# Sixteen-head attention with an MLP behind it: output projections moved into the last batch, norms of the MLP run a pair ahead, four channel chunks added before the mean

## The diff under test

The output projections of the first two pairs run on TensorE during the last batch of the attention, one group in each quad, one chunk behind each head's share of transposes; DVE adds them to X there. Of the other four groups two run before the first MLP pair and two inside it. The norm of MLP pair t + 1 runs during MLP pair t, its first group in the middle of the first product, its second around the second product. In all norms of this layer DVE adds the four chunks to one first, so that a mean is one matmul. In the query stage means and variances of pair t + 1 stand between the two projections of pair t, and ACT takes both logarithms before both exponentials.

```diff
+class FoldedNorm(Norm):
+
+
+    def signals(self, folds):
+        self.folds = folds
+        return self
+
+    def dve_fold(self, dve, src, i):
+        s = self.s2
+        dve.tensor_tensor(s[:, 0:2], src[:, 0:2], src[:, 2:4], ALU.add).then_inc(self.folds.sem, 1)
+        dve.wait_ge(self.folds.sem, self.folds.at(i, 2 * self.nth - 1))
+        dve.tensor_tensor(s[:, 2], s[:, 0], s[:, 1], ALU.add).then_inc(self.folds.sem, 1)
+
+    def pe_mean(self, pe, i):
+        pe.wait_ge(self.folds.sem, self.folds.at(i, 2 * self.nth))
+        pe.matmul(self.mean_ps, self.core.mean_w, self.s2[:, 2], start=True, stop=True).then_inc(self.mu.sem, 1)
+
+    def dve_fold_squares(self, dve, i):
+        s = self.s2
+        dve.wait_ge(self.sq.sem, self.sq.at(i, self.nth))
+        dve.tensor_tensor(s[:, 0:2], s[:, 0:2], s[:, 2:4], ALU.add).then_inc(self.folds.sem, 1)
+        dve.wait_ge(self.folds.sem, self.folds.at(i, 3 + 2 * self.nth))
+        dve.tensor_tensor(s[:, 0], s[:, 0], s[:, 1], ALU.add).then_inc(self.folds.sem, 1)
+
+    def pe_var(self, pe, i):
+        pe.wait_ge(self.folds.sem, self.folds.at(i, 4 + 2 * self.nth))
+        pe.matmul(self.var_ps, self.core.mean_w, self.s2[:, 0], start=True, stop=True).then_inc(self.var.sem, 1)
...
-    norms = [Norm(core, told, u, 0, 2 * u, 2 * u + 1).memory(r) for u in range(2)]
+    folds = s("folds", 8)
+    norms = [FoldedNorm(core, told, u, 0, 2 * u, 2 * u + 1).memory(r).signals(folds) for u in range(2)]
...
-        def statistics(t):
-            for u in range(2):
-                pe.wait_ge(norms[u].nrm.sem, norms[u].nrm.at(t))
-                norms[u].pe_mean(pe, lambda c: X[:, c, bass.ds(t * (2 * N) + u * N, N)], t)
+        def means(t):
+            for u in range(2):
+                norms[u].pe_mean(pe, t)
+
+        def variances(t):
             for u in range(2):
                 norms[u].pe_var(pe, t)
 
-        def queries(t, first):
-            for u in range(2):
-                if not first:
-                    pe.wait_ge(q_ready.sem, q_ready.at(t, 4 * u - 4))
-                pe.wait_ge(q_normed.sem, q_normed.at(t, 4 * u + 4))
-                project(pe, core, 2 + u, Wq, lambda k: yq[u][:, k, :]).then_inc(q_sum.sem, 1)
-
-        statistics(0)
-        statistics(1)
-        queries(0, True)
+        def queries(t, u, first):
+            if not first:
+                pe.wait_ge(q_ready.sem, q_ready.at(t, 4 * u - 4))
+            pe.wait_ge(q_normed.sem, q_normed.at(t, 4 * u + 4))
+            project(pe, core, 2 + u, Wq, lambda k: yq[u][:, k, :]).then_inc(q_sum.sem, 1)
+
+        def queries_and_next(t, first):
+            means(t + 1)
+            queries(t, 0, first)
+            variances(t + 1)
+            queries(t, 1, first)
+
+        means(0)
+        variances(0)
+        queries_and_next(0, True)
         with pe.Fori(1, pairs - 1) as t:
-            statistics(t + 1)
-            queries(t, False)
-        queries(pairs - 1, False)
+            queries_and_next(t, False)
+        for u in range(2):
+            queries(pairs - 1, u, False)
         pe.wait_ge(q_ready.sem, q_ready.at(pairs))
...
+        def output_part(i, c):
+
+            if c % 2 == 0:
+                if i == 0:
+                    pe.wait_ge(v_ready.sem, v_ready.at(TURNS - 1, 6))
+                else:
+                    pe.wait_ge(residual_added.sem, residual_added.at(0, 4 * i - 2 + c))
+            for k in range(C):
+                mm = pe.matmul(part(3, c), Wo[:, k, c * P:(c + 1) * P], qT[:, k, i * N:(i + 1) * N], start=k == 0,
+                               stop=k == C - 1)
+            if c % 2:
+                mm.then_inc(out_sum.sem, 1)
...
+                if q < QUADS and last and u:
+                    output_part(q - 4, n)
                 if there(q - 1, first):
                     transposes(t, q - 1, n, first)
...
-        pe.wait_ge(attention_ready.sem, attention_ready.at(TURNS))
-
-
-        def output(t):
-
-            for u in range(2):
-                pe.wait_ge(hidden_ready.sem, hidden_ready.at(t))
-                pe.wait_ge(residual_added.sem, residual_added.at(t))
-                project(pe, core, 2 + u, Wo,
-                        lambda k: qT[:, k, bass.ds(t * (2 * N) + u * N, N)]).then_inc(out_sum.sem, 1)
-
-        def behind_it(t, more):
-
-            for u in range(2):
-                pe.wait_ge(residual_added.sem, residual_added.at(t, 4 * u + 4))
-                pe.wait_ge(mlp_added.sem, mlp_added.at(t))
-                norms[u].pe_mean(pe, lambda c: X[:, c, bass.ds(t * (2 * N) + u * N, N)], t + behind)
-            for u in range(2):
-                norms[u].pe_var(pe, t + behind)
-            if more:
-                for u in range(2):
-
-                    pe.wait_ge(hidden_ready.sem, hidden_ready.at(t))
-                    pe.wait_ge(residual_added.sem, residual_added.at(t, 4 * u + 4))
-                    project(pe, core, 2 + u, Wo,
-                            lambda k: qT[:, k, bass.ds(t * (2 * N) + 2 * N + u * N, N)]).then_inc(out_sum.sem, 1)
+        def output(t, u):
+
+            project(pe, core, 2 + u, Wo, lambda k: qT[:, k, bass.ds(t * (2 * N) + u * N, N)]).then_inc(out_sum.sem, 2)
+
+        def mlp(t, first, outputs, ahead):
+
             for q in range(8):
                 u = q // 4
                 if q == 0:
                     pe.wait_ge(fc_in.sem, fc_in.at(1))
-                if q < 2:
-
-                    pe.wait_ge(residual_added.sem, residual_added.at(t + 1 if more else t, 4 * q + 4))
                 if q % 4 == 0:
                     pe.wait_ge(norm_ready.sem, norm_ready.at(t, 4 * u + 4))
-                if q >= 2:
+                if q < 2:
+
+                    pe.wait_ge(residual_added.sem, residual_added.at(2 if first else 3, 4 * q + 4))
+                if q >= 2 or not first:
                     pe.wait_ge(hidden_ready.sem, hidden_ready.at(t, 4 * (q - 1)))
                 for m in range(4):
                     j = (q % 4) * 4 + m
...
                         mm = pe.matmul(part(2 + q % 2, m), fc[:, k, j * P:(j + 1) * P], norms[u].yc[:, k, :],
                                        start=k == 0, stop=k == C - 1)
                 mm.then_inc(fc_sum.sem, 1)
+                if q == 3:
+                    if not first:
+                        pe.wait_ge(mlp_added.sem, mlp_added.at(t, -4))
+                    if ahead:
+                        norms[0].pe_mean(pe, t + behind + 1)
+                if q == 5 and ahead:
+                    norms[0].pe_var(pe, t + behind + 1)
+            if outputs:
+                pe.wait_ge(hidden_ready.sem, hidden_ready.at(t, 28))
+                output(t + 3, 0)
+            if not first:
+                pe.wait_ge(mlp_added.sem, mlp_added.at(t))
+            if ahead:
+                norms[1].pe_mean(pe, t + behind + 1)
             pe.wait_ge(proj_in.sem, proj_in.at(1))
             for u in range(2):
                 pe.wait_ge(hidden_ready.sem, hidden_ready.at(t, 16 * (u + 1)))
+                if ahead:
+                    pe.wait_ge(norms[u].lnv.sem, norms[u].lnv.at(t + behind + 1, u + 1))
                 project(pe, core, u, pj, lambda k: hid[u][:, k, :], k_chunks=F // P).then_inc(proj_sum.sem, 1)
-
-        output(0)
-        with pe.Fori(0, pairs - 1) as t:
-            behind_it(t, True)
-        behind_it(pairs - 1, False)
+                if u == 0 and ahead:
+                    norms[1].pe_var(pe, t + behind + 1)
+                if u == 0 and outputs:
+                    output(t + 3, 1)
+
+        means(behind)
+        pe.wait_ge(attention_ready.sem, attention_ready.at(TURNS))
+        output(2, 0)
+        variances(behind)
+        pe.wait_ge(residual_added.sem, residual_added.at(2))
+        output(2, 1)
+        mlp(0, True, True, True)
+        with pe.Fori(1, pairs - 1) as t:
+            mlp(t, False, False, True)
+        mlp(pairs - 1, False, False, False)
...
+        def fold(t, i):
+            for u in range(2):
+                norms[u].dve_fold(dve, xo(t, u), i)
+
+        def norm_ahead(t, first):
+            for u in range(2):
+                if not first:
+                    dve.wait_ge(q_normed.sem, q_normed.at(t, 4 * u - 4))
+                norms[u].dve_center(dve, xo(t, u), t)
+            for u in range(2):
+                norms[u].dve_fold_squares(dve, t)
+
+        def norm_scaled(t):
             for u in range(2):
                 norms[u].scale(dve, t)
 
-        def queries(t):
-            for u in range(2):
-                dve.wait_ge(q_sum.sem, q_sum.at(t, u + 1))
-                for c in range(C):
-                    dve.tensor_scalar(qT[:, c, bass.ds(t * (2 * N) + u * N, N)], part(2 + u, c), vec_("q_b", c), scale,
-                                      ALU.add, ALU.mult).then_inc(q_ready.sem, 1)
-
-        norm_ahead(0)
-        with dve.Fori(0, pairs - 1) as t:
-            norm_ahead(t + 1)
-            queries(t)
-        queries(pairs - 1)
+        def queries(t, u):
```

(177 more changed lines are left out.)

## What the kernel has to compute

```python
B, L, S, D, F = 16, 100, 361, 512, 2048
y = layer_norm(x, ln1_w, ln1_b)                     # mean and variance over the 512 channels
q, k, v = heads(y @ q_w + q_b), heads(ctx @ k_w + k_b), heads(ctx @ v_w + v_b)
scores = where(mask, q @ k.T / sqrt(32), min)
out = softmax(scores) @ v                           # (B, 16, L, 32), put back to (B, L, 512)
hidden = x + out @ cproj_w + cproj_b
y = layer_norm(hidden, ln2_w, ln2_b)
return hidden + gelu(y @ fc_w + fc_b) @ proj_w + proj_b
```

## Where the time went without the edit

| what | value |
|---|---|
| time, median of 3 runs | 3159.27 us (3155.25 to 3165.43) |
| the profiled execution's own time | 3159.77 us |
| its span | 3158.0 us |
| PE / DVE / ACT / POOL busy share of the span | 91% / 63% / 43% / 21% |
| query stage of this layer, first to last projection's end | 1347.4 to 1427.2 us |
| attention stage | 1427.2 to 1995.5 us |
| output projections, norms and MLP | 1995.6 to about 2430 us |
| bytes moved at 1990-2000 and 2000-2010 us | 122 and 426 GB/s |
| DVE subtraction of the mean, or scaling, 128x800 | 1.00 us |
| ACT square, 128x800 | 0.88 us |
| ACT logarithm, exponential, 128x200 | 0.43, 0.37 us |
| ACT table load | 1.28 us |
| one mean or variance, four chunks (8 PE records) | 1.62 us |

### Profiler output for the unedited kernel

One profiled execution on the slowest core, in us unless ns is written; L12 is line 12 of the kernel. 1 busy time (PEld: TensorE's weight loads), 2 busy tenths in 40 slices (PEclk: granted clock), 3 DMA queues, 4 the chain that ended last, 5 costly groups with the idle time before them and its releaser, 6 DMA issues.

```text
span 3158.0 us, 54224 instructions
## 1 busy us (share of the span) xinstructions
PE 2862.6 (91%) x18304; PEld 2232.6 (71%) x18304; DVE 1976.0 (63%) x4824; ACT 1365.7 (43%) x3457; POOL 664.9 (21%) x436
## 2 busy tenths in 40 slices
PE   7999998878999998689999998899988789999986
PEld 7555555866888887685455454899988668888866
DVE  2877877358999999334555555210100689999993
ACT  1888887533444443263444444321321234444432
POOL 0111110024444445100000000000000344444440
PEclk9999999988999999899999998899999889999998
DMA  2110100323333333100000000300001333333340
GB/s 104 36 34 22 34 32 3 126 65 97 91 90 89 89 89 100 59 27 20 20 28 19 19 28 1 147 0 0 0 0 78 88 90 90 89 89 90 91 118 22
DMA packets 96162, 182.78 MB, mean 58 GB/s; under 512 B 10122, under 2 KB 87498, under 8 KB 92462
## 3 DMA queue, kind: packets, MB, share of 16 engines
q1 hardware_dynamic: 96046, 181.27, 18.7%
HBM read 171.34 MB, written 9.90 MB: 57 GB/s over the span
## 4 chain that ended last, share of the span: by engine, by line
PE 66%; DVE 12%; issue 9%; ACT 8%; POOL 1%; DMA 1%; DVEq 0%; SPq 0%; ACTq 0%; POOLq 0%
PE psum L471 19%; PE psum L276 11%; PE psum L1820 6%; PE psum L1702 4%; PE psum L1265 3%; PE psum L462 3%; DVE psum L670 3%; ACT arena L1468 2%; ACT arena L2010 2%; PE psum L1757 2%; PE psum L1715 2%; PE psum L478 2%; PE psum L1277 2%; PE psum L252 2%; DVE arena L685 2%
## 5 line engine op out<-in xcount | busy, mean ns | idle before, releaser
L471 PE MATMUL psum<-arena 128*128 128x200 f32 x4096 | 773.2, 347 | 51.4 <-DVE arena L838 18.6
L471 PEld LDWEIGHTS psum<-arena 128*128 128x128 f32 x4096 | 723.4, 198 | 135.6 <-issue 79.3
L1069 POOL TENSOR_TENSOR arena<-arena 128x800 f32<-128x800 f32 x256 | 454.8, 1780 | 457.1 <-DVE psum L670 457.1
L685 DVE TENSOR_TENSOR_SCAN arena<-arena,psum 128x808 f32<-128x808 f32 x256 | 469.9, 1836 | 39.0 <-PE psum L462 23.8
L276 PE MATMUL psum<-arena 128*128 128x200 f32 (+1 forms) x2048 | 354.6, 336 | 14.7 <-POOLq L139 13.3
L276 PEld LDWEIGHTS psum<-arena 128*128 128x128 f32 x2048 | 351.6, 192 | 16.0 <-POOLq L139 13.3
L1468 ACT ACTIVATE arena<-arena 100x361 f32<-100x361 f32 x512 | 300.4, 590 | 87.5 <-DVE arena L1379 85.8
L1049 POOL TENSOR_TENSOR arena<-arena 128x800 f32<-128x800 f32 x80 | 140.5, 1756 | 868.3 <-DVE arena L693 692.1
L670 DVE TENSOR_TENSOR psum<-arena 128x808 f32<-128x808 f32 x256 | 280.1, 1094 | 5.8 <-DVE arena L685 0.5
L1379 DVE CUSTOM_DVE_ANT_0 arena<-psum,arena 100x361 f32<-100x361 f32 x512 | 254.1, 530 | 45.4 <-ACT arena L1468 37.9
L1265 PEld LDWEIGHTS psum<-arena 100*128 100x128 f32 x1536 | 146.3, 142 | 131.1 <-ACT arena L1480 60.3
(11 more groups left out here) (128 smaller groups left out, 4036.0 us busy)
## 6 DMA issues: line engine op xcount, KB each, us to landing
arena<-v_rows SPq DMA_DIRECT2D x512, 202.0 KB, 3.2
arena<-ctxT SPq DMA_DIRECT2D x32, 722.0 KB, 4.2
arena<-L_w SPq DMA_DIRECT2D x9, 1024.0 KB, 10.3
arena<-L_w SPq DMA_DIRECT2D x8, 1152.0 KB, 16.1
v_rows<-arena SPq DMA_DIRECT2D x32, 202.0 KB, 2.1
arena<-L_fc SPq DMA_DIRECT2D x4, 1024.0 KB, 7.8
arena<-L_pj SPq DMA_DIRECT2D x4, 1024.0 KB, 17.1
arena<-xT SPq DMA_DIRECT2D x4, 800.0 KB, 12.3
```

The source lines that it names most:

```text
L471: mm = pe.matmul(chunk(bank, j), m.W[n][:, k, c * P:(c + 1) * P], src[:, k, :], start=k == 0, stop=k == C - 1)
L685: dve.tensor_tensor_scan(m.ring[n % 4].rearrange("p j e -> p (j e)"), m.we[:, cc].rearrange("p j e -> p (j e)"), m.kv, 0.0, ALU.mult, ALU. ...
L1069: pool.tensor_tensor(sv, sv, rb, ALU.mult).then_inc(sem("r_states"), 1)
```

## On the chip

The kernel now needs 2.5% less time.

The changed kernel takes 3082.65 us (median of 4 runs, 3076.93 to 3084.0) against 3162.35 us (4 runs, 3155.25 to 3167.61) of the kernel before, run beside it on the same chip: a ratio of 0.975, 95% interval 0.9731 to 0.9769, about 80 us less. The profiled spans are 3158.0 and 3075.0 us.

| stretch | before, us | after, us | difference |
|---|---|---|---|
| up to the last layer-1 adds in front of the first norm | 1347.3 | 1346.2 | -1.2 |
| query stage, to the end of the last projection | 79.9 | 62.5 | -17.3 |
| attention stage, to DVE's last attention output | 568.3 | 565.8 | -2.5 |
| output projections, norms and MLP | 434.5 | 375.9 | -58.6 |
| last layer | 728.0 | 724.5 | -3.5 |

A forecast was written before the change was run, and what follows sets the result against it. The prediction took TensorE and the norms in front of it to bound both touched stages. Gains of 15 + 2 + 58 = 75 us, less 3 us held back, gave 3087 us, 8 in 10 between 3074 and 3105 us.

The forecast's parts named there:

- Output projections leave the MLP stage: MLP stage: the first output projection, 13.8 us, and one of 10.8 us leave it, 25 us gained.
- the last batch pays nothing and gains 2: Attention's last batch: a group's projection, 5.4 us, fits into a quad of about 8.8 us; gain 2 us with the tail.
- A norm of a later pair costs 2.2 us in place of 8.3 us, twice: MLP stage: run ahead of time, a norm costs four short matmuls and a logarithm wait; 6 us less twice.
- The last pair gives back its bare norm: MLP stage, last pair: norm of 15.3 us and 2.9 us of lowered clock fall to some 2.2 us; 16 us less.
- The first pair's wait shrinks by 5 us: MLP stage, first pair: the wait of 6.9 us shrinks to about 2 us, 5 us gained.
- two output projections just cover the load of the first weight: Before the first MLP pair: the weight's load, 12 us behind the attention's end, should just be covered by two output projections.
- Query stage, 15 us: Query stage: some 5 us less for each of three steps; first norm loses two table loads and most matmuls; 15 us together.
- 3 us held back for lost clock and queues behind DVE: Whole sum: 3 us taken back from the 75 us gain for lost clock and queues behind DVE.
- The way to slower: Clock 0.50 through query stage (+43 us), moved projections (+22), first outputs (+11), last batch +10: about 3170 us; slower 0.02.

## Afterwards

### Why the prediction was right, and where its sizes were off

The prediction of 3087 us, with a range from 3074 to 3105 us, came by adding three gains, 15 us in the query stage, 2 us in the last batch and 58 us in the MLP stage, less 3 us held back; measured were 3082.65 us. The main cause of the outcome is in the MLP stage, 58.6 of the 78.4 us that the three touched stages gave. Two of the four pairs' output projections left it for the last batch of the attention: 24.6 us. The other 34.0 us are the norms, which no longer stand in front of the products. With the norms put back between the pairs the kernel took 3118.23 us, 37 us more than changed; with the two pairs' output projections put back behind the attention it took 3107.5 us, 26 us more. (Both are estimates against 3081 us, what the changed kernel would take beside those runs by its ratio of 0.975.) TensorE's waits on other engines behind the first pair fell from 14.1 to 1.0 us.

- **Output projections leave the MLP stage, 25 us; the last batch pays nothing and gains 2.** Right. Taken off are 13.8 and 10.8 us. The last batch had no key and value projections to fill TensorE, its clock was 0.50 there, and with the projections it is 1.00 and the attention stage 2.5 us shorter. That the filling itself does it was shown with 64 matmuls whose results nobody reads, added to the kernel before: its attention stage was 2.9 us shorter. The Trainium skill, in "TensorE: Matmul & The Clock Gate", section "What's actually happening", says that the default state is the throttled one and activity releases it; the traces agree, 0.50 without the extra matmuls and 1.00 with them.
- **A norm of a later pair costs 2.2 us in place of 8.3 us, twice.** Right: the last pairs start 88.8 us apart (86.6 us of products), where pairs started 105.7 us apart with 10.8 us of output projections. That is 2.1 us a norm; inside the first pair it is 1.6 us. Together 12.9 us against the 12 counted.
- **The last pair gives back its bare norm of 15.3 us and the 2.9 us of lowered clock behind it, less the norm's new 2.2 us.** Right: its first product follows the pair before at once and takes 43.3 us, 16.1 us gained against the 16 counted. With the norms put back between the pairs, each gap of some 12 us cost another 2 to 3 us of lowered clock in the product behind it.
- **The first pair's wait shrinks by 5 us, and two output projections just cover the load of the first weight.** Right: from the attention's end to the first product the changed kernel takes 12.7 us, 10.8 of them projection, so 1.9 us are left of 6.9. It is as close as it can be: the projections end at 1987.22 us, the load at 1987.26 us.
- **Query stage, 15 us: the mis-sized term.** It gave 17.3 us, and the split was wrong. The prediction took 5 us from each of three steps between projections, and so counted nothing for what stands ahead of the first projection, though it named the first norm's table loads. Only two steps had a wait to lose, and gave 4.6 and 5.3 us: before, the statistics of the next pair stood ahead of a pair's projections, so the last two pairs' projections followed each other without a gap (21.67 us in one piece). From the first projection to the last the stage lost 9.1 us (57.5 to 48.4). The other 8.2 us came ahead of the first projection, 22.4 us from the stage's start before and 14.2 us after, and there not from table loads: the stretch from the stage's start to the second pair's first mean was hardly shorter, 12.2 us against 12.9. The first norm's logarithms and exponentials with their loads fell from 6.8 to 2.1 us of the chain, but DVE's adding came into it, 2.1 us before the mean and 0.9 us before the variance, two scalings by DVE stood there in place of one (1.9 against 1.0 us), and behind them the adding of the second pair's chunks, 0.9 us. The granted clock in these 10 us was 0.50, where it was 0.97. What moved was the second norm's statistics: 9.4 us of them stood in front of the first projection, now 1.9 us do, 7.5 of the 8.2 us. How much of the stage's gain is the order and how much the pairing of logarithms and exponentials stays open; with four-matmul means put back 10.8 us of the 17.3 remained for the two.
- **3 us held back for lost clock and queues behind DVE.** Not needed: the touched stages gave 78.4 us against the 75 us summed. So of the 7 to 8 us by which the gain was larger than the 72 us forecast, 3.4 us are the terms, the query stage above all, and 3 us the amount held back; the rest lies in stretches that the change doesn't touch.
- **The way to slower, a clock of 0.50 through the query stage and the projections.** It didn't come: the clock was 0.50 for 10 us ahead of the first query projection, 0.91 in the 10 us behind and then 1.00 to the end of that stage, and 1.00 in the last batch.

The chunk adds, by which a mean is one matmul in place of four, pay in the MLP stage only together with the order. With the four-matmul means and variances put back into the new order the kernel took 3106.63 us, 26 us more: 17.4 us in the MLP stage, 4.1 us of it in each later pair, and 6.5 us in the query stage. So of the norms' 34.0 us in the MLP stage the new order alone keeps 16.6. With the adding alone, the norms between the pairs, the stage took 413.6 us, 37.7 us more than changed: the whole 34.0 us are gone, and 3.7 us more. A norm that nothing covers did get shorter, from 18.2 to 14.4 us with the clock lost behind it, by the adding and the paired logarithms; but in the kernel before only the last pair's was uncovered, and with the norms between the pairs three are.

The rows of the kernel before that show the mis-sized term, from its chain of waits:

```profile
1360.28 5.72 PE psum L237 x16
...
1369.69 10.84 PE psum L276 x64
```

L237 is the mean of the second pair's norm, behind the end of the first norm's scaling (1360.24 us); its subtraction, square and variance follow it, and then comes the first projection.

### What to carry to other kernels

Where one engine bounds a loop and a norm stands between two big products, look at what stands open between them as a chain over all engines, and start the next one's chain inside the current product: short pieces of it cost the bounding engine their own length only (0.34 us each here, against 11.6 us open between two pairs and some 2 to 3 us of lowered clock behind them). Work that is ready early belongs where the filler of a software pipeline runs out, as in the last batch here, where it cost nothing. When summing a gain over the steps of a pipelined loop, count the steps that really had the wait, and look at what was queued ahead of the first one.

### What the runs showed of the hardware

Adding work made a stage shorter: 64 matmuls that nobody reads, in the last batch, took 2.9 us off it, since TensorE's clock stayed at 1.00 and a quad took 8.2 us in place of 8.8.

A table load on ACT didn't wait for what the function behind it waited for. The lines of ACT in the changed kernel from 1965 to 2360 us (busy us, mean ns, then idle time before and its releaser):

```profile
L302 ACT ACT_TABLE_LOAD x7 | 9.0, 1283 | 0.1
L307 ACT ACT_TABLE_LOAD x7 | 9.0, 1283 | 0.1
...
L302 ACT ACTIVATE arena<-psum,arena 128x200 f32<-128x200 f32 x8 | 3.3, 428 | 67.6 <-PE psum L298 67.6
```

All 67.6 us of waiting for the variance stand in front of the logarithm (L302), and 0.1 us in front of its table loads: they ran ahead of that wait. Only the exponential's load (L307) lies behind the variance. The Trainium skill, in "ScalarE: Activation LUTs", section "What ACT_TABLE_LOAD costs", gives a switch of tables 1283 ns for the load and about 1380 ns of drain. The load agrees; the drain doesn't show here: with the norms between the pairs the load started at 2198.28 us, 0.02 us behind the logarithm, and the exponential at 2199.57 us, 0.01 us behind the load.
